# A two-layer audio tower on one core: kept keys in the first pass, 251 token columns, and a new order of loads and stages

**Trace summary.** The page is one execution under the profiler, slowest core; times in us unless marked ns, Lnnn a source line. Parts: engine busy times, 40 slices in busy tenths (PEclk is TensorE's granted clock), DMA queues, the critical chain, the costliest instruction groups (busy, mean ns, idle before and its releaser), DMA issues.

```text
span 1130.5 us, 24608 instructions
## 1 busy us (share of the span) xinstructions
PE 1022.4 (90%) x8540; PEld 782.5 (69%) x8540; DVE 764.1 (68%) x1679; ACT 728.6 (64%) x1265; POOL 98.8 (9%) x98
## 2 busy tenths in 40 slices
PE   1478899999999999999999999999999999998664
PEld 1356677777777777777777777777777777766433
DVE  2234486868687686868687786868686876866562
ACT  0132585766767685867767686867667676867470
POOL 8000101010000101010100101010100001010100
PEclk9799999999999999999999999999999999999976
DMA  2602212121111212121201212121211112120200
GB/s 81 177 11 29 40 30 40 37 37 37 23 26 28 47 28 46 30 38 37 36 25 26 36 28 47 28 38 37 37 38 26 27 25 46 29 40 1 35 5 9
DMA packets 45929, 40.67 MB, mean 36 GB/s; under 512 B 6674, under 2 KB 45644, under 8 KB 45900
## 3 DMA queue, kind: packets, MB, share of 16 engines
q1 hardware_dynamic: 45900, 40.30, 17.7%
HBM read 10.28 MB, written 4.11 MB: 13 GB/s over the span
## 4 chain that ended last, share of the span: by engine, by line
PE 61%; DVE 22%; issue 9%; ACT 3%; DMA 2%; SPq 1%; DVEq 1%; ACTq 0%
PE bank L736 12%; PE bank L924 9%; PE bank L764 9%; DVE g_ext L1105 8%; PE bank L942 3%; PE bank L875 3%; PE pair L866 3%; PE pair L833 3%; PE bank L934 2%; PE bank L745 2%; PE bank L901 2%; PE pair L827 2%; DVE f_stats L1004 1%; PE pair L886 1%; PE pair L828 1%
## 5 line engine op out<-in xcount | busy, mean ns | idle before, releaser
L1117 DVE SCALAR_TENSOR_TENSOR gpr<-gpr,bank 128x1024 f32<-128x1024 f32 x128 | 151.3, 1215 | 55.8 <-PE bank L875 52.2
L1105 DVE TENSOR_REDUCE g_ext<-pair 128x4 f32<-128x1004 f32 x128 | 149.9, 1193 | 12.9 <-PE pair L845 11.2
L687 ACT ACTIVATE gpr<-pair 128x1024 f32<-128x1024 f32 x128 | 129.3, 1025 | 40.9 <-PE pair L886 40.5
L693 ACT ACTIVATE gpr<-gpr 128x1024 f32<-128x1024 f32 x128 | 133.9, 1062 | 6.8 <-DVE gpr L1117 6.7
L690 ACT ACTIVATE gpr<-gpr 128x1024 f32<-128x1024 f32 x128 | 135.7, 1061 | 0.0
L924 PE MATMUL bank<-f_yt,w 128*128 128x256 f32 x512 | 123.4, 385 | 0.8 <-ACT f_yt L613 0.8
L671 ACT ACTIVATE fpr<-pair 128x768 f32<-128x768 f32 x128 | 98.9, 814 | 21.6 <-PE pair L869 19.9
L924 PEld LDWEIGHTS bank<-f_yt,w 128*128 128x128 f32 x512 | 92.4, 190 | 13.7 <-ACT f_yt L613 1.0
L886 PE MATMUL pair<-g_Q,g_K 128*128 128x256 f16 x512 | 77.9, 275 | 9.7 <-DVE g_ext L1105 9.7
L845 PE MATMUL pair<-g_K,g_Q 128*128 128x256 f16 x512 | 77.5, 275 | 6.9 <-DMA g_K<-nl_ 2.4
L764 PE MATMUL bank<-gpr,g_V 128*32 128x256 f32 (+1 forms) x1024 | 71.3, 397 | 6.1 <-ACT g_pv L676 6.1
(11 more groups left out here) (196 smaller groups left out, 2148.2 us busy)
## 6 DMA issues: line engine op xcount, KB each, us to landing
f_Q<-f_qh SPq DMA_DIRECT2D x32, 128.0 KB, 3.4
f_K<-f_kh SPq DMA_DIRECT2D x32, 128.0 KB, 3.9
g_Q<-g_qh SPq DMA_DIRECT2D x32, 128.0 KB, 3.8
g_K<-g_kh SPq DMA_DIRECT2D x32, 128.0 KB, 4.2
xs<-in_x SPq DMA_DIRECT2D x16, 128.0 KB
f_Q<-f_ql SPq DMA_DIRECT2D x16, 128.0 KB, 4.1
f_K<-f_kl SPq DMA_DIRECT2D x16, 128.0 KB, 4.3
g_Q<-g_ql SPq DMA_DIRECT2D x16, 128.0 KB, 5.0
```

Of the source, the lines that this page charges most:

```text
L687: ac.activation(slots, sco.bank(stage)[:].rearrange("p k t -> p (k t)"), ACT.Ln).then_inc(g_log.sem, 1)
L693: ac.activation(slots, slots, ACT.Exp, scale=-1.0).then_inc(sg.pr.sem, 1)
L1105: ve.tensor_reduce(g.ext[:, :, 2 * n2:2 * n2 + 2].rearrange("p k j -> p j k"), sco.bank(stage)[:].rearrange("p h (k t) -> p h k t", k=2)[: ...
L1117: ve.scalar_tensor_tensor(t, t, CLOSEST, shift[:, None, :].to_broadcast([P, 2, 2 * TP]), ALU.max, ALU.subtract).then_inc(g_shift.sem, 1)
```

**Old kernel.**

| what | value |
|---|---|
| median of three runs | 1136.07 us (1134.02 to 1137.16) |
| the profiled execution's own time; its span | 1132.29 us; 1130.5 us |
| PE busy, whole span | 1022.4 us, 90% |
| DVE busy; ACT busy | 764.1 us, 68%; 728.6 us, 64% |
| PE busy from 0 to 30 us, from 30 to 60 us | 4.65 us; 16.16 us |
| PE busy from 500 to 570 us; granted PE clock there | 69.11 us; 1.00 |
| PE busy from 1070 to 1100 us, from 1100 to 1131 us; clock | 18.56 us, 0.81; 15.68 us, 0.61 |
| chain of waits | PE 61%, DVE 22%, issue 9%, ACT 3%, DMA 2% |

**Task.**

```python
def reference(x, ...):                                   # x: (16, 250, 256)
    s = conv(pad(x, 32 zeros ahead), decay_w)            # 32 taps along the tokens -> 251 tokens
    h = (s @ Wv.T + bv * sum(decay_w)) @ Wo.T + bo
    y = layernorm(h)                                     # causal attention, every fourth key left out
    q, k, v = heads(y @ Wq + bq), heads(y @ Wk + bk), heads(y @ Wv + bv)
    att = where(tril & (key % 4 != 3), q k^T / 4, -inf)
    h = h + merge(softmax(att) v) @ Wp + bp
    y = layernorm(h)                                     # feed-forward, 1024 hidden, float8 rounding
    h = h + fq16(fq8(relu(y @ w1.T + b1)) @ fq8(w2).T + fq16(b2))
    y = layernorm(h)                                     # attention by distance
    q, k, v = ...                                        # with wq, wk, wv
    d2 = maximum(|q|^2 + |k|^2 - 2 q k^T, 1e-12)
    h = h + merge(softmax(-sqrt(d2)) v) @ wo.T + bo
    y = layernorm(h)                                     # one of 8 experts, 100 places each, over all items
    best = argmax(softmax(y @ w_gate)); kept = cumsum(one_hot(best)) - 1 < 100
    return h + gate * kept * (y @ w_expert + b_expert)
```

**Change tried.** It does these things: the first pass of the first attention multiplies only the keys with index not 3 modulo 4 (96 of 128, 189 of 252 columns), read with a stride; products, evictions and reductions take 251 of the 256 token columns; the filter's first block stops at column 160; a value bank holds eight heads, with 12 instead of 8 probability slots in the first attention; taps and input are loaded first, the filter weights next, and the weights of later stages after the first item's `f_kl` and `f_m`; the four large memsets move from POOL to DVE, the initial semaphore increments from SP to ACT; and the lists of stages have a new order and other lags.

```diff
+KEPT = P // 4 * 3
+KEPT2 = (T + 1) // 4 * 3
 PLAN = {
...
+    "tensor": [("g_b4", 3), ("g_c2", 3), ("ff_b", 2), ("f_m", 1), ("g_c3", 3), ("g_b5", 3), ("tok_s", 0),
+               ("f_w", 1), ("f_b0", 1), ("f_b1", 1), ("g_t", 2), ("g_c4", 3), ("f_b2", 1), ("g_c5", 3),
+               ("f_b3", 1), ("g_q", 2), ("g_k", 2), ("g_v0", 3), ("g_b6", 3), ("g_c6", 3), ("g_b7", 3),
+               ("tok_h", 0), ("f_b4", 1), ("f_v0", 1), ("g_sq", 2), ("g_c7", 3), ("f_b5", 1), ("g_w", 2),
+               ("f_b6", 1), ("g_v1", 3), ("f_b7", 1), ("f_t", 0), ("g_n0", 3), ("g_a0", 2), ("g_a1", 2),
+               ("f_v1", 1), ("g_n1", 3), ("g_a2", 2), ("g_a3", 2), ("f_n0", 1), ("g_u", 3), ("f_n1", 1),
+               ("g_a4", 2), ("g_o", 3), ("f_q", 0), ("g_a5", 2), ("f_u", 1), ("f_k", 0), ("g_b0", 2), ("f_o", 1),
+               ("g_b1", 2), ("g_a6", 2), ("g_t2", 3), ("g_b2", 2), ("g_a7", 2), ("moe0", 3), ("f_t2", 1),
+               ("moe1", 3), ("g_b3", 2), ("ff_a0", 1), ("f_a0", 0), ("g_near", 2), ("count", 3), ("f_a1", 0),
+               ("ff_a1", 1), ("g_c0", 2), ("f_a2", 0), ("f_a3", 0), ("ff_a2", 1), ("f_a4", 0), ("g_c1", 2),
+               ("ff_a3", 1), ("f_a5", 0)],
...
-VALUES = [f"{h}_v{n}" for h in "fg" for n in range(4)]
+VALUES = [f"{h}_v{n}" for h in "fg" for n in range(2)]
...
-        NPF, NPG = 8, 12
+        NPF, NPG = 12, 12
...
+            load(toep[:, 0, :], conv[0:P, :], loaded_taps)
+            load(toep[0:TIN - P, 1, :], conv[P:TIN, :], loaded_taps)
...
                     if first(b):
+                        load_filter()
                         load_others()
...
+                    if stage == "f_kl" and first(b):
+                        load_hidden()
...
+                    if first(b):
+                        load_second()
...
-            pe.wait_ge(loaded_filter, 16 * N_FILTER)
-            pe.wait_ge(made, SMALL)
-            pe.wait_ge(pre_dve, 1)
+            pe.wait_ge(loaded_taps, 16 * N_TAPS)
...
+                        pe.matmul(bank[:, n * TP:n * TP + P + TAPS], xs[:, 0, n * P:(n + 1) * P], toep[:, 0, 0:P + TAPS],
+                                  start=True, stop=False, skip_group_check=True)
...
                 if stage == "tok_h":
+                    if first(b):
+                        combine_filter()
...
-                            pe.matmul(o, f.Q[0:LEAD, h, 0:P], f.K[0:LEAD, h, 0:P], start=True, stop=False)
-                            mm = pe.matmul(o, identb[:, :], mask_q[:, :], start=False, stop=True)
+                            pe.matmul(o, f.Q[0:LEAD, h, 0:P], kept(f.K[0:LEAD, h, 0:P]), start=True, stop=False, skip_group_check=True)
+                            mm = pe.matmul(o, identb[:, :], mask_q[:, :], start=False, stop=True, skip_group_check=True)
...
-                            pe.matmul(o, f.Q[0:LEAD, h, P:TP], f.K[0:LEAD, h, :], start=True, stop=False, skip_group_check=True)
-                            mm = pe.matmul(o[:, P:TP], identb[:, :], mask_q[:, :], start=False, stop=True,
+                            pe.matmul(o, f.Q[0:LEAD, h, P:TP], kept(f.K[0:LEAD, h, 0:T + 1]), start=True, stop=False, skip_group_check=True)
+                            mm = pe.matmul(o[:, KEPT:KEPT2], identb[:, :], mask_q[:, 0:KEPT2 - KEPT], start=False, stop=True,
...
-                    pe.wait_ge(sig.pr.sem, sig.pr.at(b, 2 * n4 + 2))
+                    pe.wait_ge(sig.pr.sem, sig.pr.at(b, 4 * n4 + 4))
...
+            for t in [f.Q, f.K, g.Q, g.K]:
+                ve.memset(t[:], 0.0).then_inc(zeroed, 1)
```

More of the change, by code:

```diff
@@ L371, in build @@
             **{f"g_a{n}": (g_ext, n + 1) for n in range(8)}, **{f"g_b{n}": (g_log, n + 1) for n in range(8)}}
-        val.readers = {f"{h}_v{n}": (s.pv, n + 1) for h, s in (("f", sf), ("g", sg)) for n in range(4)}
-        SMALL, MADE = 26, 30
+        val.readers = {f"{h}_v{n}": (s.pv, n + 1) for h, s in (("f", sf), ("g", sg)) for n in range(2)}
+        SMALL = 26
         settles = sem("settles")
@@ L393, in turns, with last_pair @@
                         yield turn, stage, sequence(name, turn, stage, it), it
+        def last_pair(slot, slots):
+            return max(n for n in range(NH // 2) if 2 * n % slots == slot)
         def first(b):
@@ L429, in lead_row, with load_filter @@
                 return bass.AP(lead[:].tensor, n * TP, [[4 * TP, 1], [0, NH], [1, TP]])
[L431 to L439, removed]
+            load(toep[:, 0, :], conv[0:P, :], loaded_taps)
+            load(toep[0:TIN - P, 1, :], conv[P:TIN, :], loaded_taps)
+            def load_filter():
+                load(wvt, halves(wts["tok_Wv"]), loaded_filter)
+                load(wot, halves(wts["tok_WoT"]), loaded_filter)
+                load(dw[:], bass.AP(wts["decay"].tensor, 0, [[0, P], [1, TAPS]]), loaded_filter)
+                load_col(4, "c_tok", loaded_filter)
+                load_row("bo", loaded_filter)
             def load_others():
@@ L460, in load_others @@
                 load(weg[:, :, D:], halves(wts["wgate"]), loaded_rest)
-                for n in ("b2", "gv", "go", "be"):
+                for n in ("gv", "go", "be"):
                     load_row(n, loaded_rest)
@@ L470, in _ @@
                 if stage == "tok_x":
-                    await_read(sp, "tok_s", b)
-                    settled(sp)
+                    if not first(b):
+                        await_read(sp, "tok_s", b)
+                        settled(sp)
                     sp.dma_start(xs[:, 0, :], x[bass.ds(i, 1), 0:P, :].rearrange("o p d -> (o p) d")).then_inc(x_in.sem, 16)
@@ L592, in _ @@
         def _(ac):
+            for s in signals:
+                ac.sem_inc(s.sem, s.per * s.by)
             nc.scalar.preload_act_table_set("natural_log_exp_and_others")
@@ L606, in high_part, with tokens @@
                 for n in range(2):
-                    src = bank[:, n * TP:(n + 1) * TP]
-                    dst = layer.parts[name][:, n, :]
+                    src = bank[:, n * TP:n * TP + T]
+                    dst = layer.parts[name][:, n, 0:T]
                     ac.activation(dst, src, ACT.Identity, bias=c[:, n:n + 1]).then_inc(sig.high.sem, 1)
+            def tokens(bank):
+                return bank[:, :].rearrange("p (k t) -> p k t", k=2)[:, :, 0:T]
             def evict(stage, b, dst, sig):
@@ L618, in _ @@
                     await_read(ac, "tok_h", b)
-                    evict(stage, b, st_, s_sT)
+                    await_result(ac, stage, b)
+                    ac.activation(st_[:, :, 0:T], tokens(gen.bank(stage)), ACT.Copy).then_inc(s_sT.sem, 1)
                 if stage in ("tok_h", "g_s"):
@@ L642, in _ @@
                     for n in range(2):
-                        ins = ac.activation(sq[:, 0, n, :], bank[:, n * TP:(n + 1) * TP], ACT.Square, bias=col[:, 4 + n:5 + n])
+                        ins = ac.activation(sq[:, 0, n, 0:T], bank[:, n * TP:n * TP + T], ACT.Square, bias=col[:, 4 + n:5 + n])
                     ins.then_inc(g_sqq.sem, 1)
@@ L646, in _ @@
                     await_result(ac, stage, b)
-                    ac.activation(nh_[:], gen.bank(stage)[0:64, 0:TP], ACT.Copy, scale=nscale[:, 0:1]).then_inc(g_nh.sem, 1)
+                    ac.activation(nh_[:, 0:T], gen.bank(stage)[0:64, 0:T], ACT.Copy, scale=nscale[:, 0:1]).then_inc(g_nh.sem, 1)
                 if stage == "f_m":
@@ L675, in _ @@
                     await_result(ac, stage, b)
-                    ac.activation(layer.pv[:, int(stage[3:]), :], val.bank(stage)[:, 0:TP], ACT.Copy).then_inc(sig.pv.sem, 1)
+                    n = 2 * int(stage[3:])
+                    ac.activation(layer.pv[:, n:n + 2, 0:T], val.bank(stage)[:, :].rearrange("p (a t) -> p a t", a=2)[:, :, 0:T], ACT.Copy).then_inc(sig.pv.sem, 1)
                 if stage[0:3] in ("g_b", "g_d", "g_e"):
                     n2 = int(stage[3:])
-                    slots = gpr[:, 2 * n2 % NPG:2 * n2 % NPG + 2, :].rearrange("p k t -> p (k t)")
+                    slots = gpr[:, 2 * n2 % NPG:2 * n2 % NPG + 2, :]
                     if stage.startswith("g_b"):
                         if 2 * n2 >= NPG:
-                            sig, n = result(f"g_v{(2 * n2 - NPG) // 4}")
-                            ac.wait_ge(sig.sem, sig.at(b, n))
+                            await_result(ac, f"g_v{(2 * n2 - NPG) // 8}", b)
                         else:
-                            await_read(ac, f"g_v{max(2 * p for p in range(NH // 2) if 2 * p % NPG == 2 * n2) // 4}", b)
+                            await_read(ac, f"g_v{last_pair(2 * n2, NPG) // 4}", b)
                         await_result(ac, stage, b)
-                        ac.activation(slots, sco.bank(stage)[:].rearrange("p k t -> p (k t)"), ACT.Ln).then_inc(g_log.sem, 1)
+                        ac.activation(slots, sco.bank(stage)[:, :, 0:2 * T], ACT.Ln).then_inc(g_log.sem, 1)
                     elif stage.startswith("g_d"):
@@ L708, in _ @@
                     for n in range(2):
```

(136 more changed lines are left out.)

72 lines of the change are left out of this document (36 added, 36 removed), and 29 rows, old and new, of the table PLAN.

**Effect.** Change in run time: -4.5%.

The changed kernel takes 1083.2 us (median of four runs, 1081.95 to 1085.99) against 1135.05 us in the runs beside it: a ratio of 0.9546, 95% interval 0.9519 to 0.9573, or 52 us less. The profiled execution took 1082.43 us, its span is 1080.3 us.

What follows compares the result with a forecast made beforehand. TensorE was taken to bound the kernel. Saving 2.2 us an item, 35 us for sixteen, plus 8 us at the start, less 2 us for the order, gave 1136 - 35 - 8 + 2 = 1095 us, between 1076 and 1118.

Steps and rivals of the forecast that it cites:

- the kept keys: First attention's first pass: 96+96 and 189+93 columns replace 128+128 and 256+128, 2,656 fewer, saving 1.16 us an item.
- TensorE bounds the turn: Mid-run: TensorE busy 69.11 of 70 us, items 62.73 us apart; time leaving its queue should leave each of sixteen items.
- Half pace for the strided keys: First pass: 4,560 strided columns would cost another 2 us an item, ending near 1127 us; no separate chance given.
- The value groups counted only for their columns: Values, with projections and hidden layer: about 250 fewer f32 columns, 0.42 us an item.
- The feared 0.9 us wait for each value group: Four eight-head value groups an item each hold TensorE 0.9 us longer: 58 us back, about 1153 us; no separate chance given.
- 251 columns and the banded filter: Per item: about 640 f16 columns (0.28 us), about 250 f32 (0.42 us), and 202 f32 in the filter (0.34 us) saved.
- 8 us at the start, not 20: Start: first token product needs only taps and input, but VectorE takes four large memsets, so 8 us gained.
- The drain is even: End: longer eight-head value groups at low clock offset two fewer evictions, so no net change.
- the new order costs 2 us: Stage lists: the new order of stages may give back about 2 us of the total gain.

Runs made afterwards that it cites:

- old start: Changed kernel with semaphore increments on SP, filter weights loaded before input, four large memsets on POOL, filter product ahead of first token product: 1095.12 us.

**Why the prediction was nearly right.**

The kernel is faster by 52 us mainly because the turn of TensorE, which bounds it, fell from 62.72 to 60.12 us; sixteen times that is 42 us. The largest part of it that was measured alone is the grouping of eight heads to a value bank: cut into four-head groups on TensorE, the kernel took 1094.6 us instead of 1083.2 us, with a turn longer by 1.03 us. The other large part lies outside the turn: with the old start alone the kernel took 1095.1 us. The prediction of 1095 us, 12 us too high, had the bound and the direction right. That its sum came so close is partly luck: it counted about 11 us too much for the kept keys and nothing for the larger value groups, which were worth 11.4 us.

- **TensorE bounds the turn, and time taken from its queue leaves every item.** Right, with limits. Over ten turns TensorE was busy 586.26 of 601.2 us after the change and 618.26 of 627.2 us before. So 3.20 us a turn left its queue, but 0.60 us came back as idle time, most of it in waits for the maxima of the second attention (`g_ext`), which rose from 3.9 to 9.4 us over ten turns.
- **The kept keys save 2,656 columns at 0.44 ns, 1.16 us an item.** This term failed. Multiplying all keys again cost 0.38 us a turn and 7.1 us in all, where 18.5 us were expected. Reading as many keys in one run, without the stride, gave another 0.51 us a turn (1074.4 us). A product over 96 of 128 or 189 of 252 strided f16 columns takes about the time of all 128 or 252; only the shorter mask products, read in one run, paid. The error was to price columns from contiguous rows and carry the price to a strided operand. Half pace for the strided keys, which the prediction named as a lesser risk, was too dark: then the pass would have become slower than before. The Trainium skill says on the page "Advanced Engine Details and Errata", section "SBUF Cachelines", that accesses which stay in one 16-byte line run at full performance. Such a line holds eight f16 elements, of which this read takes six, and these runs show that the product is slower all the same (a key product and its mask take 0.104 us with the stride and 0.090 us without); here the measurement decides.
- **The value groups counted only for their columns, and as a risk of waiting.** The sum lacked their gain. Cutting each group in two, with the same columns and evictions, cost 1.03 us a turn and 11.4 us in all. A change from full-width products to products of 32 columns and back takes TensorE about 0.24 us, and the change to eight heads halves the number of these groups. The row was there to be read: before the change four heads of the second attention held TensorE for 1.00 us behind a gap of 0.10 us, while 512 columns at 1.7 ns make 0.87 us. That it is the change of width that costs is seen where a value group is followed by another product of 32 columns: eight heads of the first attention then take 1.30 us, and 1.41 us ahead of a full-width product. The Trainium skill states on the page "TensorEngine Tiling (Array Packing)", section "Key Properties", that a change of tiling mode drains the engine; the 0.24 us agree with that, though the trace does not show the drain itself.
- **The feared 0.9 us wait for each value group** did not come. Over ten turns the listed waits of TensorE are 9.4 us for the maxima of the second attention, 2.3 us for a logarithm and 1.4 us for the normed rows `g_y`; none is for values.
- **251 columns and the banded filter at 1.7 ns an f32 column.** The price was right, the conclusion for the filter wrong. With 256 columns in filter, projections and hidden layer the turn grew by 0.26 us, as the projections and hidden layer alone give. The filter itself became 0.32 us shorter, and TensorE then waited that much longer for `g_y`: with the short and with the long filter the stretch from the hidden layer's second product to the flip (transposition) of `g_y` is 7.17 us. Nothing was gained there in the steady turns. The f16 columns and those of the values were not tried alone.
- **8 us at the start, not 20.** Mis-sized: 11.9 us. With the old start put back, the first token product begins 19 us later; in the changed kernel the filter product of 4.38 us lies behind it, so the first product that uses the filter comes 14.6 us earlier than with the old start, and the first `count` product, near an item's end, 12.9 us earlier. The four memsets on VectorE were not in the way: they took 1.76 us each and the input landed after them.
- **The drain is even, and the new order costs 2 us.** Neither is borne out, though the order was not tried alone. The three draining turns became 20.3 us shorter, 12.5 us more than the new pace gives. On the other side the first `count` product comes 1.5 us later than before the change, and with the old start it came 14.4 us later (210.8 against 196.4 us). So the new lists moved work from the drain to the fill (by 196 us TensorE had executed 1243 instructions, before the change 1117), and the early start pays for it there. With four parts undone (all keys, four-head groups, old start, 256 f32 columns) the kernel was still about 13 us faster than before; how much of this is the order, the late loads or the other columns is open. One piece of the order has a row: a value group now stands directly ahead of the other product of 32 columns, which spares one change of width a turn.

**What to carry to other kernels.**

Price a matmul by a row with the same way of reading: leaving columns out with a stride can save nothing, while reading as many in one run does. (Storing the kept columns side by side would allow that; what the storing costs was not tried.) When groups of narrow products alternate with full-width ones, subtract the columns from the group's time; what remains is paid per group, and larger groups, or narrow groups next to each other, save it. A stage made shorter inside a stretch that another engine sets moves nothing: compare the stretch's two ends in both traces before counting the gain. And when the order of a pipeline changes, read the fill and the drain together, since work can move from one to the other.

**What the runs showed of the hardware.**

- A moving f16 operand that reads three of every four elements took about 0.06 us for 96 columns, as 128 contiguous ones did (a key product and its mask took 0.117 us with 128 columns and 0.104 us with 96 strided ones, and the shorter mask explains these 0.013 us). With 96 contiguous columns the two took 0.090 us, 0.014 us less.
- Each group of 32-column products among full-width ones cost about 0.24 us beside its columns, of which 0.10 us is a gap ahead of it that the trace does not list as idle time. Directly ahead of another product of 32 columns, a group held TensorE 0.11 us less (1.30 against 1.41 us).
- A wait can be partly hidden in the trace: the filter became 0.32 us shorter and the whole of it went into a wait for `g_y`, while the row lists 0.16 us of idle time. The ends of matmuls are modelled in the profile, so the start of the next instruction is the safer reading.
